# Sixteen-head attention, last query tile: the P tiles of two neighbouring key blocks are added on VectorE before the matmul that sums them

**Profiler page.** The page is one execution under the profiler, slowest core; times in us unless marked ns, Lnnn a source line. Parts: engine busy times, 40 slices in busy tenths (PEclk is TensorE's granted clock), DMA queues, the critical chain, the costliest instruction groups (busy, mean ns, idle before and its releaser), DMA issues.

```text
span 2483.6 us, 34508 instructions; the slowest of 8 cores (2450.8 to 2483.6 us)
## 1 busy us (share of the span) xinstructions
PE 2288.5 (92%) x11454; PEld 968.4 (39%) x11454; DVE 1558.9 (63%) x2447; ACT 1285.4 (52%) x1947; POOL 21.8 (1%) x33
## 2 busy tenths in 40 slices
PE   5888799989799988999999988898989989999999
PEld 1333344444344433544444422332332234444444
DVE  4588666687556678585958556464432257667683
ACT  4866445423375556262625224567788855445360
POOL 1000000000000000000000000000000000000000
PEclk9999899999899999999999989899999999999999
DMA  9466752758320021000302340111030040000000
GB/s 218 112 193 190 133 119 72 213 142 202 68 28 1 1 68 57 17 35 1 68 34 35 80 94 1 44 68 35 1 103 1 1 136 1 34 1 35 1 35 34
DMA packets 83960, 168.40 MB, mean 68 GB/s; under 512 B 5200, under 2 KB 32080, under 8 KB 83792
## 3 DMA queue, kind: packets, MB, share of 16 engines
q1 hardware_dynamic: 64080, 139.79, 18.5%
q0 software_dynamic: 19712, 26.41, 7.3%
HBM read 165.34 MB, written 27.26 MB: 78 GB/s over the span
## 4 chain that ended last, share of the span: by engine, by line
PE 74%; DVE 8%; ACT 6%; DMA 6%; issue 5%; DVEq 0%; ACTq 0%; SPq 0%; POOL 0%; POOLq 0%
PE ps L1331 18%; PE ps L1305 17%; PE ps L621 4%; PE ps L1590 4%; PE ps L490 4%; PE ps L1747 3%; PE ps L1763 3%; PE ps L1625 2%; PE ps L1769 2%; PE ps L1009 2%; PE ps L1587 2%; PE ps L1057 2%; ACT p L1825 2%; PE ps L965 2%; PE ps L633 1%
## 5 line engine op out<-in xcount | busy, mean ns | idle before, releaser
L1331 PE MATMUL ps<-h,wpr 128*128 128x512 bf16 x2048 | 449.4, 380 | 0.0
L1825 ACT ACTIVATE p<-ps,neg 128x1024 bf16<-128x1024 f32 (+1 forms) x320 | 295.5, 983 | 91.2 <-PE ps L1747 90.5
L1331 PEld LDWEIGHTS ps<-h,wpr 128*128 128x128 fp8e4 x2048 | 200.7, 98 | 242.4 <-issue 1.9
L1305 PE MATMUL ps<-u,wfcB 128*128 128x512 bf16 x1024 | 224.2, 381 | 5.2 <-ACT h L1363 5.2
L1305 PE MATMUL ps<-u,wfcA 128*128 128x512 bf16 x1024 | 224.3, 380 | 3.9 <-DMA wfcA<-wfcq 3.9
L1363 ACT ACTIVATE h<-ps 128x512 bf16<-128x512 f32 x256 | 152.4, 595 | 115.7 <-PE ps L1305 104.0
L621 PE MATMUL ps<-h,cn 128*128 128x512 bf16 x768 | 177.6, 388 | 16.3 <-ACT h L694 15.7
L1414 DVE TENSOR_TENSOR acc<-acc,h 128x512 f32<-128x512 f32 x248 | 171.1, 690 | 30.0 <-ACT h L1363 10.9
L1464 DVE SCALAR_TENSOR_TENSOR ft<-fmean,negc,ps 128x512 f32<-128x512 f32 x64 | 47.8, 748 | 212.3 <-PE ps L1331 187.5
L1419 DVE TENSOR_TENSOR acc<-acc,hsq 128x512 f32<-128x512 f32 x248 | 171.1, 690 | 0.7 <-issue 0.7
L1366 ACT ACTIVATE hsq<-h 128x512 bf16<-128x512 bf16 x256 | 161.2, 630 | 14.0 <-DVE acc L1419 6.0
(11 more groups left out here) (272 smaller groups left out, 3227.2 us busy)
## 6 DMA issues: line engine op xcount, KB each, us to landing
qaA<-wprT SPq DMA_DIRECT2D x32, 512.0 KB, 8.9
qaD<-wfcT SPq DMA_DIRECT2D x32, 512.0 KB, 9.1
qs<-wfcT SPq DMA_DIRECT2D x32, 512.0 KB, 5.2
qs<-wprT SPq DMA_DIRECT2D x32, 512.0 KB, 5.6
x<-xs_a SPq DMA_DIRECT2D x7, 2048.0 KB, 10.0
x<-xT SPq DMA_DIRECT2D x4, 2048.0 KB, 17.1
wpr<-wprq SPq DMA_DIRECT2D x2, 4096.0 KB, 16.5
xs_a<-x SPq DMA_DIRECT2D x4, 2048.0 KB, 7.3
```

Source lines behind the costliest of these rows:

```text
L1305: i = T.matmul(self.bank(self.fbank(call, t, m)), self.wfc(m)[:, c, :], sb["u"][:, self.fu(call, t), c, :], start=(c == 0), stop=(c == 7))
L1331: i = T.matmul(self.bank(self.fbank(call, t, 32 + m)), sb["wpr"][:, c, m * 128:m * 128 + 128], self.hx(c), start=(c == 0), stop=(c == 31))
L1825: S.activation(sb["p1"][:, i % 4, :, c0:], src[:, :, c0:], AF.Exp, bias=sb["neg1"][:, t, p:p + 1], scale=0.125).then_inc(*s["p1"].up(i))
```

**Starting point.**

| what | value |
|---|---|
| time, median of 3 runs (lowest to highest) | 2604.63 us (2470.02 to 2608.45) |
| the profiled execution: its own time | 2485.01 us |
| its span on the slowest core, core 7 (all cores) | 2483.6 us (2450.8 to 2483.6) |
| mean granted TensorE clock of core 7 | 0.978 |
| busy over the span: PE, ACT, DVE | 2288.5, 1285.4, 1558.9 us |
| busy from 1850 to 2000 us: PE, ACT, DVE | 135.27, 128.20, 35.54 us |
| granted TensorE clock from 1850 to 2000 us | 1.00 |
| first and last exp of the attention (L1825) | 1475.8, 2007.8 us |

**Task.**

```python
def _L1_attn_ref(x, wq, bq, wk, bk, wv, bv, wo, bo):
    def proj(w, b):
        y = jnp.einsum('bsd,ed->bse', x, w) + b
        return y.reshape(B, S, N_HEADS, HEAD_DIM).transpose(0, 2, 1, 3)
    q = rope(proj(wq, bq))
    k = rope(proj(wk, bk))
    v = proj(wv, bv)
    score = jnp.einsum('bhqd,bhkd->bhqk', q, k) / math.sqrt(HEAD_DIM)
    causal = jnp.tril(jnp.ones((S, S), dtype=bool))
    score = jnp.where(causal[None, None], score, -jnp.inf)
    attn = jax.nn.softmax(score, axis=-1)
    out = jnp.einsum('bhqk,bhkd->bhqd', attn, v)
    out = out.transpose(0, 2, 1, 3).reshape(B, S, DIM)
    return jnp.einsum('bsd,ed->bse', out, wo) + bo
```

**Patch.** For the last tile, pairs p = 0 to 5 and key blocks kb = 0 to 11, VectorE adds the P tiles of blocks kb and kb + 1 (both heads, 128 x 1024 elements) into one of four new buffers, pp, in the SBUF region of u. The two matmuls with the ones matrix are issued once for the added tile, two steps later, and not once per step. The exp that writes a p1 buffer again waits for the add too, and an add waits for the sums matmuls that read its pp buffer.

```diff
--- before.py
+++ after.py
@@ -168,7 +168,7 @@
         "pe2", "ev", "xst0", "xst1", "xst2", "xst3",
         "wk1", "wv1", "wq1", "wo1", "bo2", "bo2d", "ofr", "cs", "xa", "xa5", "xa6", "xa7",
         "kg", "raw", "swp", "rt", "rot", "vev1", "nsq", "nmm", "nmx", "nb", "nbmm", "nbl", "neg1", "kmx",
-        "s1", "p1", "m1", "o1", "ol", "orv", "ov", "wog", "woe", "xsb"]
+        "s1", "p1", "pa", "pas", "m1", "o1", "ol", "orv", "ov", "wog", "woe", "xsb"]
 
 
 class Kern:
@@ -305,6 +305,7 @@
         at("wk1", [128, 8, 1024], BF16, rx + 16 * K)
         at("wv1", [128, 8, 1024], BF16, rx + 48 * K)
         at("wq1", [128, 8, 1024], BF16, rx + 32 * K)
+        at("pp", [128, 4, 2, 512], BF16, ru + 8 * K)
         at("kT", [128, 8, SEQ], BF16, so)
         at("v", [128, 16, 1024], BF16, so + 32 * K)
         at("wo1", [128, 8, 1024], BF16, so + 64 * K)
@@ -1664,6 +1665,8 @@
             V.wait_ge(*s["xa"].ge((0, 1, 2, 4, 8)[t]))
             if t >= 2:
                 V.wait_ge(*(s["wog"].ge(0, 7) if t == 3 else s["kg"].ge(0 if t == 2 else 3, 15)))
+            if t == 4:
+                V.wait_ge(*s["pas"].ge(282))
             self.ln_cast(self.lkey(t), sb["x"][:, 0], self.uq(t))
         elif kind == "LB":
             self.ln_dve1(self.lkey(t), self.uq(t), self.lbank(t))
@@ -1760,14 +1763,37 @@
             T.wait_ge(*s["ofr"].ge(i - 1, 0))
         for h in range(2):
             hp = slice(64 * h, 64 * h + 64)
-            T.matmul(self.bank(4, c0)[hp, :], sb["v"][:, kb, p * 128 + 64 * h:p * 128 + 64 * h + 64], sb["p1"][:, i % 4, h, c0:],
+            m = T.matmul(self.bank(4, c0)[hp, :], sb["v"][:, kb, p * 128 + 64 * h:p * 128 + 64 * h + 64], sb["p1"][:, i % 4, h, c0:],
                      start=first, stop=last)
-        if first and i:
+        if self.added(steps, i):
+            pass
+        else:
+            if self.added(steps, i - 1):
+                self.pe_added(steps, i - 2)
+            if first and i:
+                T.wait_ge(*s["ofr"].ge(i - 1, 1))
+            for h in range(2):
+                hp = slice(64 * h, 64 * h + 64)
+                m = T.matmul(self.bank(5, c0)[hp, :], sb["ones1"][:, 0:64], sb["p1"][:, i % 4, h, c0:], start=first, stop=last)
+        m.then_inc(*s["o1"].up(i))
+        if self.added(steps, i) and kb % 2 == 0 and kb:
+            self.pe_added(steps, i - 2)
+
+    def added(self, steps, i):
+
+        return i >= 0 and steps[i][0] == 3 and steps[i][1] < 6 and steps[i][2] < 12
+
+    def pe_added(self, steps, i):
+
+        s, T, sb = self.s, self.T, self.sb
+        kb = steps[i][2]
+        T.wait_ge(*s["pa"].ge(i))
+        if kb == 0:
             T.wait_ge(*s["ofr"].ge(i - 1, 1))
         for h in range(2):
             hp = slice(64 * h, 64 * h + 64)
-            m = T.matmul(self.bank(5, c0)[hp, :], sb["ones1"][:, 0:64], sb["p1"][:, i % 4, h, c0:], start=first, stop=last)
-        m.then_inc(*s["o1"].up(i))
+            m = T.matmul(self.bank(5)[hp, :], sb["ones1"][:, 0:64], sb["pp"][:, i // 2 % 4, h, :], start=(kb == 0), stop=False)
+        m.then_inc(*s["pas"].up(i))
 
     def pe_attn1(self):
         s, T, sb = self.s, self.T, self.sb
@@ -1821,6 +1847,8 @@
         S.wait_ge(*s["s1"].ge(i))
         if i >= 4:
             S.wait_ge(*s["o1"].ge(i - 4))
+            if self.added(steps, i - 4):
+                S.wait_ge(*s["pa"].ge((i - 4) // 2 * 2))
         src = self.ps[:, i % 2 * 1024:i % 2 * 1024 + 1024].rearrange("p (h n) -> p h n", h=2)
         S.activation(sb["p1"][:, i % 4, :, c0:], src[:, :, c0:], AF.Exp, bias=sb["neg1"][:, t, p:p + 1], scale=0.125).then_inc(*s["p1"].up(i))
 
@@ -1864,6 +1892,14 @@
     def dve_mask(self, steps, i):
         s, V, sb = self.s, self.V, self.sb
         t, p, kb = steps[i]
+        if self.added(steps, i) and kb % 2:
+            if i // 2 >= 4 and self.added(steps, i - 9):
+                V.wait_ge(*s["pas"].ge(i - 9))
+            V.wait_ge(*s["p1"].ge(i))
+            j = i - 1
+            if i == 193:
+                V.wait_ge(*s["kg"].ge(3, 15))
+            V.tensor_tensor(sb["pp"][:, j // 2 % 4], sb["p1"][:, j % 4], sb["p1"][:, i % 4], ALU.add).then_inc(*s["pa"].up(j))
         if kb < 4 * t:
             return
         tri = sb["tri"].rearrange("p (o n) -> p o n", o=1).to_broadcast([128, 2, 128])
```

**Forecast.** ScalarE's exps were taken to bound the last tile's full steps; 2.7 us gained at projection items, less 1 us for late additions, gave about 2 us off 2604.6 us: 2602.6 us, range 2466 to 2611 us.

**After the run.** New time over old: 1.0023, so close to no change.

The kernel after takes 2475.09 us (median of 20 runs, lowest 2470.76), the kernel before 2469.93 us over 20 runs. The ratio is 1.0023 with a 95% interval of 1.0016 to 1.0030: the change is slower by about 5.7 us by the ratio and 5.2 us between the medians, small and clear of noise. The medians are over all 20 runs, the ratio is over the undisturbed ones, and two of the three runs behind the 2604.63 us that stand ahead of the prediction were disturbed.

The account below looks back on a forecast made before the run.

Parts of the forecast that it names:

- ScalarE sets the pace in the full steps: Last tile, full steps: ScalarE, not TensorE, sets the pace; 1.05 us from exp to exp against about 0.9 us of TensorE.
- One addition takes 0.69 us: Each of 36 added VectorE additions of 1024 elements takes 0.69 us, 25 us in all, on a mostly idle engine.
- Ten item turns without a sums pair give back 0.27 us each, 2.7 us: Changed steps of the last tile: about 20 projection items, half in turns without sums, so 10 x 0.27 = 2.7 us less.
- 1 us off for late additions: Additions queued behind the projection's 0.75 us epilogue finish about when a later exp wants its buffer; gain cut by 1 us.
- Most of the TensorE time saved falls where it would wait anyway: Last tile: 36 removed matmul pairs save TensorE about 10 us, most of it where TensorE would wait for an exp anyway.
- The strongest way to be slower: Late additions hold the exp at some 16 places by 0.4 us each, 6 us, so net 4 us more: 2609 us.

**Why the prediction was wrong.**

The forecast was 2 us less; measured were 5.7 us more. The step that failed is that TensorE time which is saved where TensorE waits anyway was priced at nothing. The main cause of the loss is TensorE's clock. With the sums matmuls of the first blocks gone, TensorE idles 1.80 us and not 1.20 us behind the start of a pair of heads, and on seven of eight cores the granted clock then falls from 2.4 to 1.2 GHz for 3.4 us in each of pairs 1, 3 and 5 (on the eighth in pairs 1 and 5), just where an output projection item and the scores for the next exp stand (four projection matmuls 1.89 us instead of 1.04 us, ScalarE waiting 1.82 us instead of 0.53 us). Putting the sums matmuls of blocks 0 to 3 back in those three pairs, with 30 of 36 additions kept, removed all three falls on every core and took the six changed pairs of the last query tile from 121.0 to 117.4 us (116.5 us before the change). And on the one core where the clock did not fall in pair 3 of the changed kernel, behind the same gap, that pair took 19.25 us against 20.15 to 20.34 us on the others.

The loss adds up from the traces. Pairs 0, 2 and 4, which have no fall, grew from 59.0 to 59.7 us: 0.7 us. Pairs 1, 3 and 5 grew from 57.5 to 61.3 us: 3.2 us of that went away with the falls (58.1 us with the matmuls put back), 0.5 us stayed. From the last exp to the end it took 477.1 us against 475.9 us: 1.2 us. That is 5.6 us, against 5.7 us measured by the ratio of the times and 5.2 us between their medians.

Point by point:

- "ScalarE sets the pace in the full steps": right, though an exp follows the one before by 1.00 to 1.01 us where no item stands, not 1.05 us. Its busy time in the six pairs was 100 us before and after, and taking matmuls out, without additions and where the clock did not fall, gave back only 1.1 us (115.4 against 116.5 us).
- "One addition takes 0.69 us": right, 688 ns.
- "Ten item turns without a sums pair give back 0.27 us each, 2.7 us": this step was mis-sized, in the number above all. The schedule puts 21 projection items into the changed steps, close to the 20 assumed, but only 7 of them, and not 10, into turns of TensorE's loop that lost their sums pair; the others kept their waits (1.70 us between two exps in the change, 1.65 us before). Three of the seven, near the start of the even pairs, shortened nothing (1.12 us in the change, 1.00 to 1.07 us before). The other four, one late in each of pairs 0, 1, 2 and 4, gave back about 0.15 us each (in pair 0, 1.43 us against 1.59 us), 0.6 us in all. With the items moved one step later, where more of them meet a turn without sums, a turn gave back 0.17 us (1.48 us against 1.65 us with the same item schedule and all sums).
- "1 us off for late additions": about the right size, another place. The additions with their waits but all matmuls cost 1.2 us in the six pairs (117.7 us), mainly as 0.05 us more behind each projection item on exps that carry the extra wait; an addition was the last thing an exp waited for only once in the six pairs, for 0.2 us. Not counted was that the last added sums are issued together with those of block 12, in the narrow steps where TensorE is late: the interval before the next pair's first exp grew from 0.87 to 1.04 us in even pairs. With the additions in place little of the 1.1 us was therefore left: the six pairs took 117.7 us with all matmuls kept and 117.4 us with 60 of the 72 taken out, neither with a fall.
- "Most of the TensorE time saved falls where it would wait anyway": the place was right, and the price of nothing that was put on it is the step that failed. In this kernel longer idle time is not free, since a fall of the clock can follow it. The forecast had no clock term at all; the falls in pairs 1, 3 and 5 cost 3.2 us, and the longer low stretch behind the last pair goes with 1.2 us more.
- The strongest way to be slower was named as late additions holding 16 exps, net 4 us. The size was near the truth by luck, since the mechanism was not: with the additions alone no such holds appeared, and the six pairs took 117.7 us.

The Trainium skill, page "TensorE: Matmul & The Clock Gate", section "What's actually happening", says that the low clock is the default and that activity of the array releases it, so that it comes back when the array is not busy enough. The traces agree: the clock was at 0.50 of full speed in the falls and 1.00 between them, and each fall in the six pairs of the change came 0.1 to 1.5 us behind the end of a gap of 1.80 us on TensorE.

What stays open: why these gaps were followed by a fall in some cases and not in others. In the change the gap in pair 3 was followed by a fall on seven cores and not on the eighth. With half of the sums left out and no additions, the same gap of 1.41 us in pair 3 was followed by a fall on four cores and by none on the other four. The low stretch behind the last pair was 6.8 us in the change and 3.4 us before, though TensorE's instructions and its idle time of 3.6 us are the same there; with the additions and all matmuls kept it was 6.8 us on seven cores and 3.4 us on one, which ended 1.3 us sooner in that part. Over all seven kernels and all cores the length goes with where the fall begins: from 3.3 to 3.9 us behind the start of the last exp it lasted 6.8 us (23 cores, 476.9 to 477.2 us from the last exp to the end), from 4.3 to 6.0 us behind it 3.4 us (33 cores, 475.7 to 476.3 us). So these 1.2 us go with the moment at which the fall comes and do not need the matmuls taken out: the kernel with the additions and all matmuls loses them too, and the change with the projection items one step later does not. What sets that moment was not tried.

**What to carry to other kernels.**

Where another engine sets the pace, taking matmuls out buys little, and may cost: ask how long TensorE's gaps become and what stands behind them, since a fall of the clock there (3.4 us here) cost 1.1 to 1.6 us, as much as all 72 removed matmuls were worth (1.1 us). Read the granted clock of short stretches in both traces before blaming the added instructions. The same gap may or may not bring a fall, so look at every core. And count by the schedule, turn by turn, which of the removed instructions stand in the turns that somebody waits for.

**What the runs showed of the hardware that was not expected.**

- In the change gaps of 1.80 us on TensorE were followed by a fall from 2.4 to 1.2 GHz in 23 of 24 cases (three pairs, eight cores), and those of 1.20 us in the kernel before by none. The length of the gap alone does not decide: in the kernel before with its projection items one step later, a gap of 1.20 us in pair 6 was followed by a fall on two cores of eight.
- Putting twelve matmuls back into the changed kernel, in place of six additions, made its six pairs 3.6 us faster.
- The low stretch behind the last pair lasted 3.4 or 6.8 us for the same instructions and the same idle time of 3.6 us, depending on when it began.
- An exp that TensorE released late started 0.05 us later where it had one more semaphore wait in front of it, for an addition already done (0.58 against 0.53 us of idle time). No run had the wait without the additions, so that it is the wait is not shown.
